# Gather stage of a graph and expert network: TensorE signals by drains instead of by its matmuls

## The chip, the cores and the metric

The kernel runs on one core of a Trainium2 chip. The metric is the device time of one execution in microseconds (us), lower is better. A core has five engines with queues of their own: TensorE (PE, matrix products), VectorE (DVE), ScalarE (ACT), GpSimd (POOL) and SyncE (SP, which issues DMAs). Engines tell each other of progress by semaphores: an instruction may add to one when it ends, and another engine waits until it has reached a value. A drain is an instruction that waits until everything ahead of it on its engine has ended; it may add to a semaphore too.

## The reference

Two graph convolutions over 12,500 nodes of 256 features with 200,000 edges and a self loop for each node, each followed by a batch norm, and then a mixture of six experts of which each row uses two. What concerns this case is the sum over edges in `gcn_conv`, which is computed twice:

```python
def gcn_conv(x, W, b, src, dst, n_nodes):
    loop = jnp.arange(n_nodes)
    s = jnp.concatenate([src, loop])
    d = jnp.concatenate([dst, loop])
    deg = jax.ops.segment_sum(ones, d, num_segments=n_nodes)
    dinv = jnp.where(deg > 0, jax.lax.rsqrt(deg), 0.0)
    norm = dinv[s] * dinv[d]
    xw = x @ W
    msg = xw[s] * norm[:, None]
    out = jax.ops.segment_sum(msg, d, num_segments=n_nodes)
    return out + b

# _L0_gnn_ref
out = gcn_conv(x, W1, b1, src, dst, N_NODES)
out = jax.nn.relu(batch_norm(out, gamma1, beta1))
out = gcn_conv(out, W2, b2, src, dst, N_NODES)
out = batch_norm(out, gamma2, beta2)
out = jax.nn.relu(out + identity)
# reference
x = x + _L0_gnn_ref(_layernorm(x, axis=-1), ...)
x = x + _L0_ffn_ref(_layernorm(x, axis=-1)[None], ...)[0]
```

## The kernel before

The rows, scaled by `dinv`, are first written to a table in memory (`messages`). Edges come sorted by their destination. They are cut into chunks of 128, and four chunks make a group, 416 groups to a layer. A group's destinations lie in a window of 64 nodes, so a group's sum is a 64 x 256 block. Layers run one after the other through the same code.

Five steps are spread over the engines, and each engine walks through the groups in its own loop:

- ACT copies the source numbers of eight chunks at a time into `idx_stage` (L735), double buffered. It waits until `chunks_used` shows that the eight chunks which used that buffer before are done (L733), and signals `stage_ready`.
- POOL issues one indirect DMA for each chunk (L612). It fetches 128 rows of 256 floats into one of the eight places of `ring`. Before each it waits until the chunk that held the place before has been used, counted one by one in `chunks_used` (L610). Its landing adds to the place's own semaphore `got`.
- PE multiplies each landed chunk by a one-hot matrix (128 x 64) that says which node of the window each edge belongs to (L1637); the four products of a group add up in one of two banks of `ps`. DVE makes the one-hot matrices two groups ahead (L1099).
- ACT copies a group's block out to `win_rows` (L746), after `chunks_used` has reached the group's last chunk, and signals `win_kept`.
- After the products of the *next* group PE transposes that block in two halves (`turn_window`, L1625 to L1629, with the transposes at L1535), and DVE adds it into the running sums `acc` at the window's place (L1110) after `win_turned`.

PE's order is thus: four products of group g, two transposes of group g - 1, four products of group g + 1. After every 16 groups (a stride) and in the middle of it, PE also does half a linear product `acc @ W` for a finished chunk of nodes (L1658). Nothing but these loops and the semaphores sets the order: there is no planner. DVE waits for `chunks_used` at whole groups (L1104), and SP's loads of `dinvT` (L519) wait for multiples of four.

Of the kernel before, what the change touches and what calls it, by code (L numbers as in the profile page):

```python
# [17 lines left out]
P = 128  # L18
# [4 lines left out]
CPG = 4  # L23
GE = EC * CPG
WIN = 64
# [22 lines left out]
def wait(eng, sem, value):  # L48

    if not isinstance(value, int) or value > 0:  # L50
        eng.wait_ge(sem, value)


def hold(eng):

    eng.nop(nofuse=True)
# [17 lines left out]
def gnn_moe(nc, N, E, x, src, dst, W1, b1, W2, b2, gamma1, beta1, gamma2, beta2,  # L74
# [38 lines left out]
    with ExitStack() as ctx:  # L113
        def sb(name, shape, dt=F32):
            return ctx.enter_context(nc.sbuf_tensor(name, shape, dt))

        def sem(name):
            return ctx.enter_context(nc.semaphore(name))
# [37 lines left out]
        win_rows = sb("win_rows", [WIN, 2, D])  # L156
        ps = ctx.enter_context(nc.psum_tensor("ps", [P, 8, 512], F32))
# [164 lines left out]
        stage_ready, chunks_used = sem("stage_ready"), sem("chunks_used")  # L322
        oh_fast, ev_fast = sem("oh_fast"), sem("ev_fast")
        win_kept, win_turned = sem("win_kept"), sem("win_turned")
# [60 lines left out]
        def strides(eng, fours, end, middle=None):  # L385


            per = STRIDE // 4

            def stride(g):  # L390
                at = 0
                if isinstance(g, int) and g == 0:
                    fours(0)
                    at = 1
                for upto, then in ((per // 2, middle), (per, end)):
                    if upto > at:
                        hold(eng)
                        with eng.Fori(at, upto) as i:
                            fours(g * per + i)
                        at = upto  # L400
                    if then:
                        then(g)

            for g in range(3):
                stride(g)
            if STRIDES > 3:
                with eng.Fori(3, STRIDES) as g:
                    stride(g)
# [3 lines left out]
        def last_banks(t):  # L412

            return 4 if t < STRIDES - 1 or (t - STRIDES) % 2 == 0 else 6
# [1117 lines left out]
        def _(pe):  # L1532
            def turn(out, in_, last_sem=None):
                n = in_.shape[0]
                return pe.transpose(out, in_, ident[0:n, 0:n])  # L1535
# [25 lines left out]
            def column_product(u, j, oh, at, start, stop):  # L1561

                return pe.matmul(deg_sums[:, at], oh_lo[u][:, j // 2, :, j % 2], oh[:, :, j], start=start, stop=stop)

            deg_zeros(True)
            with pe.Fori(0, DSTEPS // DBUF) as b:
                for n in range(DBUF // DBASE):
                    base = pe.value_load(base_i[0:1, bass.ds(b * (DBUF // DBASE) + n, 1)], min_val=0, max_val=NHI - 1)
                    for k in range(n * DBASE, (n + 1) * DBASE):
                        pe.wait_ge(deg_onehot, b * DBUF + k + 1)  # L1570
                        hold(pe)
                        for j in range(DCH):
                            last = column_product(k, j, oh_win[k], bass.ds(base, HWIN), False, False)
# [27 lines left out]
            for c in range(4):  # L1601
                last = pe.matmul(ps[0:NHI // 4, NT + 1, c * LOW:(c + 1) * LOW], counted_in.rearrange("p (h c) -> p c h", c=4)[:, c, :],
                                 ident[0:LOW, 0:LOW], start=True, stop=True)
# [6 lines left out]
            def aggregate(run):  # L1610

                done = run * GATHERS

                def product(j, s):
                    for k in range(KH):
                        last = pe.matmul(ps[:, k, 0:GWIN], slots[:, s, k * P:(k + 1) * P], onehot_gen[:, j, :],
                                         start=j == 0, stop=j == CPG - 1)
                    return last

                def landed(s, use):  # L1620
                    pe.wait_ge(got[s], 16 * (use + done // SLOTS + 1))

                def turn_window(g, u):
                    pe.wait_ge(win_kept, g + 1 + run * NG)
                    wait(pe, ev_fast, g - 1 + run * NG if not isinstance(g, int) or g > 1 else 0)  # L1625
                    hold(pe)
                    for k in range(KH):
                        last = turn(ps[:, 2 + u, k * WIN:(k + 1) * WIN], win_rows[:, u, k * P:(k + 1) * P])
                    last.then_inc(win_turned, 1)  # L1629

                def fast(i, q):
                    g, u = i * 4 + q, q % 2
                    pe.wait_ge(oh_fast, g + 1 + run * (NG + 2))
                    for j in range(CPG):
                        s = (q * CPG + j) % SLOTS
                        landed(s, i * 2 + (q * CPG + j) // SLOTS)
                        pe.matmul(ps[0:WIN, u, 0:D], onehot[:, u, j, 0:WIN], slots[:, s, :],  # L1637
                                  start=j == 0, stop=j == CPG - 1).then_inc(chunks_used, 1)
                    if not isinstance(g, int) or g > 0:
                        turn_window(g - 1, 1 - u)  # L1640

                def general(i, u):
                    g = i * 2 + u

                    for j in range(CPG):
                        landed(u * CPG + j, i)
                    hold(pe)
                    with pe.Fori(0, NW) as k:
                        s = g * NW + k
                        pe.wait_ge(oh_gen[run], s + 1)  # L1650
                        pe.wait_ge(ev_gen[run], s + 1)
                        for j in range(CPG):
                            last = product(j, u * CPG + j)
                        last.then_inc(mm_gen[run], 1)

                def lin_part(t, m, bank=4):
                    for k in range(KH):
                        last = pe.matmul(ps[:, bank + m, 0:CH], wconv[:, run, k, m * P:(m + 1) * P],  # L1658
                                         acc[:, k, bass.ds(t * CH, CH)], start=k == 0, stop=k == KH - 1)
                    return last  # L1660

                def lin_begin(t):

                    wait(pe, lin_scaled[run], t)
                    for m in range(KH - 1):
                        lin_part(t, m)

                def lin_finish(t):

                    lin_part(t, KH - 1).then_inc(lin_done[run], 1)  # L1670

                def lin(t):
                    lin_begin(t)
                    lin_finish(t)

                def fours(i):
                    for q in range(4):
                        fast(i, q)

                def stride_middle(g):  # L1680
                    if not isinstance(g, int) or g >= 2:
                        pe.wait_ge(ev_fast, g * STRIDE + run * NG)
                        lin_begin(g - 2)

                def stride_end(g):
                    if not isinstance(g, int) or g >= 2:
                        lin_finish(g - 2)

                with pe.If(bad == 0):
                    strides(pe, fours, stride_end, stride_middle)  # L1690
                    turn_window(NG - 1, (NG - 1) % 2)
                    pe.wait_ge(ev_fast, NG * (run + 1))

                    for t in range(STRIDES - 2, NCH):
                        wait(pe, lin_scaled[run], t if t == STRIDES - 2 else t - 1)
                        for m in range(KH):
                            last = lin_part(t, m, last_banks(t))
                        last.then_inc(lin_done[run], 1)
                with pe.Else():
                    with pe.Fori(0, NG // 2) as i:  # L1700
                        for u in range(2):
                            general(i, u)
                    pe.wait_ge(agg_done, run + 1)
                    lin(0)
                    with pe.Fori(1, NCH) as t:
                        lin(t)
# [200 lines left out]
```

## Time and profile before

| what | value |
|---|---|
| median of 3 runs | 6361.38 us (6357.77 to 6370.28) |
| the profiled execution's own time | 6359.47 us |
| its span | 6357.3 us |
| mean granted TensorE clock over the span | 0.716 of full speed |
| busy: PE, POOL, DVE, ACT | 69%, 54%, 29%, 19% |
| gathers L612: number, busy, mean | 3328, 3148.2 us, 946 ns |
| products L1637: matmul records, busy, mean | 6656, 2797.6 us, 544 ns |

One product in 32-bit floats stands in the trace as two matmul records, each with its weight load (PEld). Durations of PE are modelled, and the start of a record is the better mark. "Idle before, releaser" in a row is the time for which the engine stood still ahead of that row and what ended it; "issue" is time in which it waited for nothing that the profile shows, and "remote" a releaser that could not be found.

### The profile page before, as it was taken

The numbers are of one execution on the slowest core, as the hardware profiler recorded it, in microseconds if no ns is written. First come the engines' busy times: TensorE is split into PE (matmuls) and PEld (weight loads), VectorE is DVE, ScalarE is ACT, GpSimd is POOL, SyncE is SP. The second block draws the span as 40 slices with busy tenths as digits, with TensorE's granted clock in tenths as the row PEclk, the third lists the DMA queues.
The fourth block names the chain that finished last, engine by engine and source line by source line (L and its number), as shares of the span: only waits on it lengthen the run. The fifth ranks groups of instructions, "written<-read, shape, count | busy, mean of one in ns | idle before, by whom it ended". The sixth has DMA issues, their size and how long they took to land. (4 is left out here: it accounts for less than half of the span.)

```text
span 6357.3 us, 79555 instructions
## 1 busy us (share of the span) xinstructions
PE 4361.0 (69%) x15178; PEld 2133.3 (34%) x15179; DVE 1869.6 (29%) x6864; ACT 1189.6 (19%) x2762; POOL 3433.7 (54%) x3661
## 2 busy tenths in 40 slices
PE   4566776766667666656666666766666665569999
PEld 4322222222222222232222222222222223458888
DVE  7311111111111112251112112212111216656665
ACT  5100000000000000120000000000000005645554
POOL 0466666666666666556666666666666662321111
PEclk5667666666666667676676677667666777679999
DMA  4633333333333333243333333333333332321111
GB/s 115 204 106 89 87 89 88 88 89 89 88 88 89 88 88 88 77 123 88 89 89 87 88 90 88 88 88 89 87 88 87 87 88 72 108 80 50 48 49 45
DMA packets 261856, 564.41 MB, mean 89 GB/s; under 512 B 67263, under 2 KB 136225, under 8 KB 261794
## 3 DMA queue, kind: packets, MB, share of 16 engines
q0 software_dynamic: 171264, 466.46, 25.4%
q1 hardware_dynamic: 90530, 97.27, 5.4%
q8 instruction: 21, 0.34, 0.0%
q14 instruction: 41, 0.34, 0.0%
HBM read 503.39 MB, written 60.09 MB: 89 GB/s over the span
## 5 line engine op out<-in xcount | busy, mean ns | idle before, releaser
L612 POOL DMA_INDIRECT ring<-messages,idx_stage x3328 | 3148.2, 946 | 1875.5 <-issue 896.1
L1637 PE MATMUL ps<-ring,onehot_mem 128*64 128x256 f32 x6656 | 2797.6, 544 | 1252.1 <-DMA ring<-messages,idx_stage 606.5
L1637 PEld LDWEIGHTS ps<-ring,onehot_mem 128*64 128x64 f32 x6656 | 948.0, 180 | 2746.5 <-DMA ring<-messages,idx_stage 1626.4
L1110 DVE TENSOR_TENSOR acc<-acc,ps 128x128 f32 x832 | 239.8, 288 | 3796.3 <-remote 1851.6
L746 ACT ACTIVATE win_rows<-ps 64x256 f32<-64x256 f32 x832 | 312.8, 377 | 2176.0 <-PE ps L1637 1011.4
L1099 DVE TENSOR_SCALAR onehot_mem<-iota_bf,tables 128x64 f32<-128x64 bf16 x3344 | 641.0, 266 | 203.0 <-issue 150.1
L1535 PE MATMUL ps<-ident,win_rows 64*128 64x64 f32 x1664 | 336.5, 294 | 398.3 <-ACT win_rows L746 305.1
L735 ACT ACTIVATE idx_stage<-tables 128x8 int32 (+1 forms) x420 | 87.2, 208 | 2367.3 <-PE ps L1637 1078.5
L1535 PEld LDWEIGHTS ps<-ident,win_rows 64*128 64x128 f32 x1664 | 205.7, 173 | 895.8 <-issue 895.8
L1842 PE MATMUL ps<-acc 128*128 128x256 f32 x2048 | 466.2, 380 | 0.8 <-ACT acc L912 0.8
L671 POOL DMA_INDIRECT out_dram<-acc x128 | 127.8, 999 | 599.1 <-DVE acc L1488 415.3
L1842 PEld LDWEIGHTS ps<-acc 128*128 128x128 f32 x2048 | 384.3, 190 | 53.8 <-issue 1.2
L1658 PE MATMUL ps<-acc,wconv 128*128 (+1 forms) x448 | 280.2, 770 | 6.2 <-DVE rows_mem L1142 3.8
L1857 PE MATMUL ps<-acc 128*128 128x256 f32 x1024 | 231.9, 379 | 0.0
L1857 PEld LDWEIGHTS ps<-acc 128*128 128x128 f32 x1024 | 193.8, 189 | 27.7
L1459 DVE TENSOR_SCALAR acc<-ps,acc 128x256 f32<-128x256 f32 x256 | 123.6, 483 | 158.3 <-issue 80.8
L922 ACT ACTIVATE acc<-ps,acc 128x256 f32<-128x256 f32 x256 | 119.4, 466 | 227.8 <-PE ps L1842 218.0
L898 ACT ACTIVATE acc<-acc 128x1029 f32 x128 | 135.9, 1062 | 69.4 <-issue 69.4
L1535 PE MATMUL ps<-ident,rows_mem 112*128 112x112 f32 (+1 forms) x336 | 59.2, 339 | 124.6 <-DVE rows_mem L1309 114.2
L1658 PEld LDWEIGHTS ps<-acc,wconv 128*128 128x128 f32 x448 | 106.7, 261 | 91.2 <-issue 83.6
L1488 DVE SCALAR_TENSOR_TENSOR acc<-ps,acc 128x256 f32<-128x256 f32 x256 | 112.1, 479 | 13.1 <-PE ps L1857 4.7
L1488 DVE SCALAR_TENSOR_TENSOR acc<-acc 128x256 f32<-128x256 f32 x256 | 112.4, 481 | 6.6
(257 smaller groups left out, 2110.1 us busy)
## 6 DMA issues: line engine op xcount, KB each, us to landing
ring<-messages,idx_stage POOLq DMA_INDIRECT x3328
rows_mem<-in_x_dram SPq DMA_DIRECT2D x54, 448.0 KB, 4.2
acc<-routed_rows SPq DMA_DIRECT2D x64, 264.0 KB
messages<-dinvT SPq DMA_DIRECT2D x23, 448.0 KB, 6.2
dinvT<-in_x_dram SPq DMA_DIRECT2D x22, 448.0 KB, 4.4
messages<-ring SPq DMA_DIRECT2D x19, 448.0 KB, 3.2
dinvT<-dinv_row SPq DMA_DIRECT2D x28, 224.0 KB
messages<-rows_mem SPq DMA_DIRECT2D x14, 448.0 KB, 3.2
```

What stands on the lines that cost most here:

```text
L612: pool.indirect_dma_start(out=slots[:, s, :], out_offset=None, in_=t_dram[layer], in_offset=bass.IndirectOffsetOnAxis(ap=idx_stage[:, u, s ...
L671: pool.indirect_dma_start(out=out, out_offset=bass.IndirectOffsetOnAxis(ap=out_idx[:, u, b:b + 1], axis=0), in_=yrow[u][:, b, :], in_offse ...
L746: act.activation(win_rows[:, u, :], ps[0:WIN, u, 0:D], ACT.Copy).then_inc(win_kept, 1)
L898: act.activation(we[u][x][:, 0:EA].unsqueeze(1), wx[:, bass.ds(e, 1), 0:EA], ACT.Copy).then_inc(expert_a, 1)
L1099: last = dve.tensor_scalar(onehot[:, u, j, 0:WIN], iota_bf[:, 0:WIN], relT[:, bass.ds(g * CPG + j, 1)], None, ALU.is_equal)
L1110: dve.tensor_tensor(sums(w, WIN), sums(w, WIN), ps[:, 2 + u, 0:KH * WIN].rearrange("p (k w) -> p k w", k=KH), ALU.add).then_inc(ev_fast, 1)
L1488: last = dve.scalar_tensor_tensor(out=yrow[u][:, b, :], in0=terms[b], scalar=wsel[:, u, x, b:b + 1], in1=into[b], op0=ALU.mult, op1=ALU.add)
L1535: return pe.transpose(out, in_, ident[0:n, 0:n])
L1637: pe.matmul(ps[0:WIN, u, 0:D], onehot[:, u, j, 0:WIN], slots[:, s, :], start=j == 0, stop=j == CPG - 1).then_inc(chunks_used, 1)
L1658: last = pe.matmul(ps[:, bank + m, 0:CH], wconv[:, run, k, m * P:(m + 1) * P], acc[:, k, bass.ds(t * CH, CH)], start=k == 0, stop=k == KH - 1)
L1842: last = pe.matmul(ps[:, 1 + 2 * x + m, 0:TOK], w_of(u, x, layer, k, m * P, (m + 1) * P), rhs[:, k, :], start=k == 0, stop=k == KH - 1)
L1857: last = pe.matmul(ps[:, 5 + x, b * D:(b + 1) * D], h2T[x][:, k, b * P:(b + 1) * P], w_of(u, x, 2, k, 0, D), start=k == 0, stop=k == KH - 1)
```

## The change

In the gather loop the four products of a group and the second transpose no longer carry a semaphore. A drain behind the four products adds four to `chunks_used` at once, and a drain behind the two transposes adds one to `win_turned`. All waits and their values, and the order of all other instructions, stay as they were.

```diff
                     for k in range(KH):
-                        last = turn(ps[:, 2 + u, k * WIN:(k + 1) * WIN], win_rows[:, u, k * P:(k + 1) * P])
-                    last.then_inc(win_turned, 1)
+                        turn(ps[:, 2 + u, k * WIN:(k + 1) * WIN], win_rows[:, u, k * P:(k + 1) * P])
+                    pe.drain().then_inc(win_turned, 1)
...
                         pe.matmul(ps[0:WIN, u, 0:D], onehot[:, u, j, 0:WIN], slots[:, s, :],
-                                  start=j == 0, stop=j == CPG - 1).then_inc(chunks_used, 1)
+                                  start=j == 0, stop=j == CPG - 1)
+                    pe.drain().then_inc(chunks_used, CPG)
```

## Rows read from the trace of the kernel before

**Rows 1.** The page, part 1: busy us (share of the span) and instructions.
```profile
PE 4361.0 (69%) x15178; PEld 2133.3 (34%) x15179; DVE 1869.6 (29%) x6864; ACT 1189.6 (19%) x2762; POOL 3433.7 (54%) x3661
```

**Rows 2.** Timeline of POOL (start, duration, line, operation, [idle before]): first and last gathers.
```profile
215.88 1.30 POOL L612 DMA_INDIRECT ring<-messages,idx_stage  x1 [83.57 <-issue]
...
2679.98 0.95 POOL L612 DMA_INDIRECT ring<-messages,idx_stage  x1 [0.30 <-issue]
...
2788.80 0.97 POOL L612 DMA_INDIRECT ring<-messages,idx_stage  x1 [6.27 <-DMA messages<-rows_mem]
...
5256.71 0.94 POOL L612 DMA_INDIRECT ring<-messages,idx_stage  x1 [0.83 <-PE ps L1637]
```

**Rows 3.** Groups by line and form: count | busy, mean ns | idle before, releasers.
```profile
L612 POOL DMA_INDIRECT ring<-messages,idx_stage x3328 | 3148.2, 946 | 1875.5 <-issue 896.1 <-PE ps L1637 564.6 <-remote 390.9
```

**Rows 4.** Timeline of POOL around two stops.
```profile
1995.34 0.95 POOL L612 DMA_INDIRECT ring<-messages,idx_stage  x1 [0.31 <-issue]
2000.04 0.95 POOL L612 DMA_INDIRECT ring<-messages,idx_stage  x1 [3.75 <-PE ps L1637]
...
2003.82 0.95 POOL L612 DMA_INDIRECT ring<-messages,idx_stage  x1 [0.30 <-issue]
...
2018.82 0.95 POOL L612 DMA_INDIRECT ring<-messages,idx_stage  x1 [0.30 <-issue]
2023.52 0.94 POOL L612 DMA_INDIRECT ring<-messages,idx_stage  x1 [3.75 <-PE ps L1637]
```

**Rows 5.** Timeline of PE around the first of these stops.
```profile
1993.15 1.11 PE L1637 MATMUL ps<-ring,onehot_mem 128*64 128x256 f32 x2 [0.18 <-DMA ring<-messages,idx_stage]
1994.19 0.47 PE L1535 MATMUL ps<-ident,win_rows 64*128 64x64 f32 x2
1995.61 3.67 PE L1637 MATMUL ps<-ring,onehot_mem 128*64 128x256 f32 x8 [0.94 <-issue]
2000.36 0.44 PE L1535 MATMUL ps<-ident,win_rows 64*128 64x64 f32 x2 [1.08 <-ACT win_rows L746]
```

**Rows 6.** Timeline of ACT in the same stretch.
```profile
1999.57 0.21 ACT L735 ACTIVATE idx_stage<-tables 128x8 int32 x1 [8.95 <-PE ps L1637]
1999.74 0.38 ACT L746 ACTIVATE win_rows<-ps 64x256 f32<-64x256 f32 x1
2000.30 0.38 ACT L746 ACTIVATE win_rows<-ps 64x256 f32<-64x256 f32 x1 [0.18 <-issue]
...
2008.07 0.38 ACT L746 ACTIVATE win_rows<-ps 64x256 f32<-64x256 f32 x1
```

**Rows 7.** Timeline of DVE in the same stretch.
```profile
2001.09 0.29 DVE L1110 TENSOR_TENSOR acc<-acc,ps 128x128 f32 x1 [0.50 <-PE ps L1535]
```

**Rows 8.** Timeline of PE and its weight loads (PEld) after that stop.
```profile
2005.38 2.31 PE L1637 MATMUL ps<-ring,onehot_mem 128*64 128x256 f32 x4 [0.18 <-issue]
...
2006.57 0.29 PEld L1637 LDWEIGHTS ps<-ring,onehot_mem 128*64 128x64 f32 x2 [0.90 <-DMA ring<-messages,idx_stage]
...
2014.08 0.65 PE L1637 MATMUL ps<-ring,onehot_mem 128*64 128x256 f32 x2 [0.48 <-DMA ring<-messages,idx_stage]
```

**Rows 9.** Timelines of POOL, PE and DVE in the routing stage.
```profile
5392.98 0.94 POOL L655 DMA_INDIRECT routed_rows<-dinvT,tables  x1 [0.30 <-issue]
...
5390.74 0.48 PE L1788 MATMUL ps<-dinvT 112*112 112x105 bf16 x7
...
5395.87 0.28 DVE L1379 TENSOR_TENSOR dinvT<-ps,dinvT 112x120 f32<-112x120 f32 x1 [4.89 <-remote]
```

**Rows 10.** Timelines of PE and ACT in the expert stage.
```profile
5651.50 1.09 PE L1535 MATMUL ps<-ident,acc 128*128 128x128 f32 x4 [34.99 <-DVE acc L1467]
...
5652.68 0.60 ACT L912 ACTIVATE acc<-ps 128x512 f32<-128x512 f32 x1 [17.53 <-PE ps L1535]
```

**Rows 11.** Line L1658 by stretch: PE busy, PEld busy, clock, DMA share, GB/s.
```profile
216.00:2681.00 2465.00, 122.01 (x188) 45.00 (x188) 0.68 0.32 91
2789.00:5258.00 2469.00, 125.63 (x188) 46.60 (x188) 0.69 0.31 88
```

## The prediction

> **What bounds the kernel now.** I read the page's busy shares first: TensorE (PE) leads with 69%, GpSimd (POOL) has 54%, and neither share tells a bound [rows 1]. The chain of waits, followed back from the end, reaches only the routing and expert stages, so the gather stage has to be read from its own timeline. The gathers run from 215.88 to 2679.98 in the first layer and from 2788.80 to 5256.71 in the second, 2464.1 + 2467.9 = 4932.0 us or 78% of the span of 6357.3 [rows 2]. That is 832 groups at 5.93 us.
>
> What paces a group? POOL issues four gathers for it. Between two stops they start every 1.25 us: 15 steps from 2000.04 to 2018.82 are 18.78 us, an instruction of 0.95 and a gap of 0.30 [rows 4]. Four are 5.0 us, so an unstopped POOL would need 2 x 1663 x 1.25 = 4157.5 us for both layers. The other 4932.0 - 4157.5 = 774.5 us are stops. The grouped row for L612 shows who ends them: matmul L1637 ends 564.6 us of POOL's idle time and "remote" (a releaser that the trace does not resolve) 390.9 [rows 3]; their sum of 955 still includes the regular gaps of 0.30 before those gathers.
>
> One stop in detail. POOL starts a gather at 1995.34 and the next only at 2000.04, after 3.75 us of waiting for L1637 [rows 4]. The products of one group end at 1993.15 + 1.11 = 1994.26, those of the next at 1995.61 + 3.67 = 1999.28 [rows 5]. ScalarE (ACT), which needs only the signal of the first of the two for its index copy and its copy of the group, starts these at 1999.57 and 1999.74 after 8.95 us of idleness, and copies the second group at 2000.30 [rows 6]. The first signal was 5.3 us late, the second about 1. Both become visible together once POOL has stopped. Just after a stop signals are quick: products that end at 2005.38 + 2.31 = 2007.69 let ACT go at 2008.07 [rows 6, 8]. After 16 gathers POOL stops again, until 2023.52 [rows 4].
>
> Is that PE's work or its signal? In the routing stage, where POOL issues a batch of indirect DMAs whose last starts at 5392.98, the L1788 products end at 5390.74 + 0.48 = 5391.22, and VectorE (DVE), which waits for them in L1379, goes at 5395.87, 4.65 us later [rows 9]. In the expert stage the transposes end at 5651.50 + 1.09 = 5652.59 and ACT goes at 5652.68, 0.09 later [rows 10]. So the signal attached to a matmul gets late while POOL issues indirect DMAs in a row, and comes free when they pause. In the gather stage that closes a circle: POOL runs until the ring's known places are used up, stops, the signals come, it runs again.
>
> **The change, part by part.** No engine instruction moves. Four signals on products and one on a transpose go, per group; two drains, each with one signal, come. 832 x 2 = 1664 drains, all on PE.
>
> *Coarser freeing.* ACT and DVE wait for whole groups, the index copies for two, SP's loads of dinvT for multiples of four; they see no difference. Only POOL waited chunk by chunk. A group now runs in the ring from signal to signal: gap 0.30, three further starts 3.75, then start of the last gather to its weight load 2006.57 - 2003.82 = 2.75 [rows 4, 8], one product 1.11 at the lower clock [rows 5] (0.65 at the higher [rows 8]), the drain, and the signal's way, for which I take the 0.29 from the turn's end, 2000.36 + 0.44, to DVE at 2001.09 [rows 5, 7]. That is 8.20 plus a drain. The ring holds two groups and POOL needs 10.0 for both, so freeing by fours costs nothing while a drain and PE's lateness stay below 1.8.
>
> *The drains on PE.* The trace shows no drain in use. Below, each costs 0.07: a turn starts at 1994.19, 0.07 before the product ahead ends at 1994.26 [rows 5], and that overlap goes. It could also be below nothing if five fewer signals themselves relieve PE. Above, by the nearest row, the restart after a wait is added: ACT's copy ends at 1999.74 + 0.38 = 2000.12 and the turn it releases starts at 2000.36, 0.24 later [rows 5, 6], so 0.31. I take 0.3, nearer to the row of a wait: that row shows PE starting with nothing loaded ahead, as I expect it behind a drain. Queued behind a drain are the turn, the next group's weights and the layer's linear product, and DVE's addition waits for the turn. A group then costs PE 3.67 for products back to back [rows 5], 0.44 for the turn and 0.6 for drains: 4.71 at the lower clock, under POOL's 5.0. The granted clock is 0.68 and 0.69 in the two stretches, a mix of the levels 1.2 and 2.4 GHz, so this is the dear side.
>
> *What is late next.* The linear product L1658 takes 122.01 + 125.63 = 247.64 us in 376 records, four to a half: 94 halves of 2.63 [rows 11]. Each holds PE for longer than the ring's slack of 1.8 - 0.3 = 1.5, so I leave 94 x 1.1 = 103 us of stops, and another 50 for groups in which PE is still catching up (4.71 against 5.0 leaves it 0.29 a group).
>
> *Sum.* 774.5 - 103 - 50 = 621 us saved. From the profiled execution's 6359.47 (2.2 outside its span; 1.9 below the median of 6361.38) that gives 5738, rounded to 5740.
>
> The step on which all this rests is that a drain's signal is quick where a matmul's is late. Bounds: quick as the 0.29 above, or late as the 5.3 of [rows 5, 6]. I take quick, since the rows show lateness only on signals that matmuls themselves carry, while ACT's copy at 2000.12 released PE within 0.24 in the middle of the gathers.
>
> The Trainium skill speaks to this on the page "PSUM — Partial Sum Buffer", section "Engine vs sequencer instructions": a signal attached to a matmul fires when that instruction completes, and a drain waits until the engine is wholly idle. By that rule a drain could only signal later than the matmul it replaces, and the change would cost something; the 5.3 and 4.65 us above disagree with the first half in this kernel. The page "Perfetto Trace Analysis", section "Sequencer-only Instruction (DRAIN, etc)", has a drain's signal pushed by the sequencer, another sender than the matmul; no row here shows it.
>
> **The rivals.**
> 1. *The drain's signal is held like the matmul's* (slower). For: nothing in the trace shows a PE signal from another sender during gathers, so the hold may lie on PE's way out. Against: other engines' signals pass. Now a run reaches 16 gathers because single chunks are freed before the hold sets in. With fours a run ends sooner: 12 gathers and a stop are 11 x 1.25 + 4.70 = 18.45, or 6.15 a group, +0.22 x 832 = +183: 6545. With eight it is 13.45, 6.73 a group, +666: 7025. It decides as soon as a run is shorter than about 15, where 5 x 14 + 18.8 is 5.93 x 15.
> 2. *PE becomes the bound.* Each drain would have to cost more than (5.0 - 4.11) / 2 = 0.44 at the lower clock; at 0.7 a group takes 5.51, 0.42 less than now, 350 saved: 6010. For: the turn is now overlapped and PE has little room. Against: gaps on PE fit the landing of gathers, and back-to-back work is followed by the higher clock in parts of these stretches.
> 3. *Matmul signals are on time as a rule* and POOL's stops come from something else that stays (slower): 832 x 0.6 = 499 us of drains lie mostly in PE's gaps; if a fifth is exposed, +100: 6460. Against it stand [rows 9, 10]. It is the way in which the Trainium skill's page "PSUM — Partial Sum Buffer", cited above, would have it.
> 4. *No change*: what the prompt signals give, coarser freeing takes. It needs stops of 0.93 a group to remain: 6360.
>
> **How the numbers follow.** Forecast 0.60 (own range 5590, where every stop goes, to 5950); PE-bound 0.08; no change 0.05; held drain 0.20; signals on time 0.07. This kernel's runs lie 0.2% apart, so a change under 0.2% can't be told. The first two are faster, 0.68; the third is the same, 0.05; the last two are slower, 0.27. The range goes from 5590 to 6550, which takes in the held drain with runs of 12 and leaves out its worst ending and little below.
>
> **What would show it.** Right: gathers 1.25 apart through most of both layers, a layer of about 2150 us, POOL's idle time ended by L1637 and "remote" down to a few hundred; ACT's copies within 0.5 us of a group's end, evenly 5 us apart; PE's idle time still ended by landings. Wrong: ACT's copies in pairs with 5 us holes and POOL stopping after 8 or 12 gathers (rival 1), or POOL waiting a little at each group with PE always busy (rival 2).

## The result and the profile after

The changed kernel takes 6459.71 us (median, 6453.63 to 6466.24) against 6364.31 for the kernel before in the same comparison: 1.015 of its time, 95% interval 1.0138 to 1.0161. It is slower by 1.5%, where 5740 us and "faster" had been forecast. The profiled execution took 6465.31 us.

The page, part 1, of the kernel after (busy us, share of the span, instructions); it answers to [rows 1]:

```profile
PE 4095.0 (63%) x15178; PEld 2286.1 (35%) x15179; DVE 1875.8 (29%) x6864; ACT 1193.3 (18%) x2762; POOL 3433.2 (53%) x3661
```

The counts are the same. PE lost busy time (its mean granted clock is 0.739 instead of 0.716, in both a mix of 1.2 and 2.4 GHz), its weight loads gained 153 us, and the rest kept theirs. The gathers of the two layers now span 2514.1 and 2515.6 us, 5029.8 instead of 4932.0 [rows 2]: of the 106 us by which the span grew (6463.2 instead of 6357.3), 98 are in the gather stage. The groups by line there, which answer to [rows 3] (count | busy, mean ns | idle before, releasers):

```profile
L612 POOL DMA_INDIRECT ring<-messages,idx_stage x3328 | 3148.3, 946 | 1975.6 <-issue 1004.5 <-PEq L1639 964.8 <-DMA messages<-rows_mem 6.3
```

POOL's stops did not go: 964.8 us of its idle time are now ended by PE's queue (PEq), by the drain of L1639, where matmuls and "remote" had ended 955. The waits of the changed kernel (us in all, times, longest) show who else stands behind the drains:

```profile
DVE acc L1110 <- PEq L1629: 3132.6, 602, 9.8
ACT win_rows L746 <- PEq L1639: 2025.5, 333, 11.7
ACT idx_stage L735 <- PEq L1639: 1637.2, 293, 10.1
...
PEld ps L1637 <- DMA ring<-messages,idx_stage: 369.3, 457, 2.3
```

ACT still waits up to 11.7 us for a group that PE needs 4 us for. The last row matters most. In the kernel before it was:

```profile
PEld ps L1637 <- DMA ring<-messages,idx_stage: 1626.4, 1703, 3.1
```

PE's weight loads waited 1626.4 us for landings then, so PE stood ready for the rows; after, 369.3. PE is now itself behind. The drains' own lines (count, shortest/median/longest ns, first and last start):

```profile
L1639 PEldq DRAIN  x832: 670/3645/6177, 225.1 to 5364.9; - x167
...
L1629 PEldq DRAIN  x832: 272/447/5353, 232.4 to 5369.2; - x167
```

A drain behind two short transposes, median 0.45 us, can take 5.35. One such place, 2006 to 2018 us, on PE, on POOL and on ACT (start, duration, ..., [idle before <-releaser]):

```profile
2006.31 0.31 PE L1535 MATMUL ps<-ident,win_rows 64*128 64x64 f32 x2 [0.23 <-issue]
2011.80 3.65 PE L1637 MATMUL ps<-ring,onehot_mem 128*64 128x256 f32 x8 [5.19 <-issue]
2016.74 0.31 PE L1535 MATMUL ps<-ident,win_rows 64*128 64x64 f32 x2 [1.30 <-issue]
```

```profile
2006.33 0.94 POOL L612 DMA_INDIRECT ring<-messages,idx_stage  x1 [0.30 <-PEq L1639]
...
2012.57 0.94 POOL L612 DMA_INDIRECT ring<-messages,idx_stage  x1 [0.30 <-issue]
2017.31 0.94 POOL L612 DMA_INDIRECT ring<-messages,idx_stage  x1 [3.79 <-PEq L1639]
```

```profile
2006.21 0.38 ACT L746 ACTIVATE win_rows<-ps 64x256 f32<-64x256 f32 x1 [3.85 <-PEq L1639]
2016.71 0.21 ACT L735 ACTIVATE idx_stage<-tables 128x8 int32 x1 [10.12 <-PEq L1639]
```

By their record the transposes are over at 2006.62; the drain behind them begins at 2006.32 and ends at 2011.50, and only then do the next products start. The last of their four gathers had started at 2007.57; with the 2.75 us from a gather's start to its weight load in [rows 4, 8], I estimate that their rows were there by 2010.3, and most of them long before. PE is idle for 5.19 us, where before it went on to the next products while a signal was late [rows 5, 6]. The drain behind those products ends at 2016.54, 1.1 us after the last of them and 4 us after the start of POOL's last gather (2012.57). So it looks as if the *end* of PE's work, as PE reports it, is kept back while POOL gathers, and not only the signal that a matmul carries; a drain waits for that end with all of PE behind it. POOL still gathers at 2011.32 and 2012.57, so this hold ended without a pause of POOL.

Counted over all 1664 drains: 1219 end within 0.3 us of the last matmul, as a rule 0.02 after it; 445 end later ("held", below), and their delays add up to 1255 us. Before, no instruction of PE waited for those ends directly. PE's queue is not slow as such: between the first and the last gather of each layer none of its other 4015 recorded instructions takes more than 0.23 us. Counted over the starts of gathers: stops of more than 2 us beyond the pace were 193 before (548 us in all) and are 290 after (805 us), mostly after 8 or 12 gathers where it was 12 to 16.

### The profile page after: what moved, and what is told of

It is laid out like the page before. It is cut to its first block and busy times, and to the rows that moved or that the text cites. A ratio compares the mean times of both kernels' runs of the same rounds, so it can differ in the third digit from the quotient of the medians.

```text
span 6463.2 us, 81219 instructions
## 1 busy us (share of the span) xinstructions
PE 4095.0 (63%) x15178; PEld 2286.1 (35%) x15179; DVE 1875.8 (29%) x6864; ACT 1193.3 (18%) x2762; POOL 3433.2 (53%) x3661
## 5 line engine op out<-in xcount | busy, mean ns | idle before, releaser
L1637 PE MATMUL ps<-ring,onehot_mem 128*64 128x256 f32 x6656 | 2489.3, 529 | 809.6 <-issue 633.7
L1637 PEld LDWEIGHTS ps<-ring,onehot_mem 128*64 128x64 f32 x6656 | 1108.8, 185 | 1863.2 <-issue 1375.6
L1535 PE MATMUL ps<-ident,win_rows 64*128 64x64 f32 x1664 | 312.7, 279 | 1152.6 <-issue 1146.9
```

## The experiments

Lines of experiments shift against those of the kernel before; operations and tiles tell which they are. In the expectations H is the theory that the ends of PE's work are withheld from everyone while POOL gathers in a row, P that a drain simply has a price, C that freeing by fours is what costs; other letters are explained there. "Ratio" is against the kernel before on the same chip, with its 95% interval.

### Which part of the change costs

**Drain behind the products only.** The transposes keep their own signal:

```diff
-                                  start=j == 0, stop=j == CPG - 1).then_inc(chunks_used, 1)
+                                  start=j == 0, stop=j == CPG - 1)
+                    pe.drain().then_inc(chunks_used, CPG)
```

> Only the drain behind a group's four products stands, with its signal of four; the transposes carry their signal as before. Theory H (while POOL issues gathers in a row, the completion of matmuls is held back from everyone, a drain as well as a semaphore, so a drain adds that PE itself stands still through the hold): most of the loss of 95 us, since this drain waits more than its plain 0.02 us in 300 of 832 cases in the changed kernel: 6420 to 6450. Rival P (a drain costs PE its plain price, overlap and restart, on each of its 1664 instances, and no more): half of the loss, near 6412. Rival C (freeing by fours is the cost): all of it, near 6460.

Measured: 6430.3 us, ratio 1.0123 (1.0106 to 1.0140), as H had it. 320 of 832 drains are held, 1281 us in all.

**Drain behind the transposes only.** The products keep a signal each:

```diff
-                        last = turn(ps[:, 2 + u, k * WIN:(k + 1) * WIN], win_rows[:, u, k * P:(k + 1) * P])
-                    last.then_inc(win_turned, 1)
+                        turn(ps[:, 2 + u, k * WIN:(k + 1) * WIN], win_rows[:, u, k * P:(k + 1) * P])
+                    pe.drain().then_inc(win_turned, 1)
```

> Only the drain behind the transposes stands; each product carries its own signal as before. H: a smaller part, 6375 to 6410, since this drain is held in 145 of 832 cases. P: the other half, near 6412. C: nothing, near 6364.

Measured: 6650.15 us, ratio 1.0463 (1.0445 to 1.0480), the dearer half by far, and dearer alone than both drains together. H (6375 to 6410), P and C all missed it. 333 of its drains are held, 2028 us in all, single ones for 10.

**Both drains without a signal**, all signals on the matmuls as before:

```diff
+                    pe.drain()   # behind the transposes
...
+                    pe.drain()   # behind the four products
```

> Both drains stand but signal nothing; every product and the second transpose carry their signal as before. P: the whole loss, near 6460. H: PE stands still in holds as in the changed kernel, while places are freed one by one: 6400 to 6450. C: no change, 6364.

Measured: 6645.59 us, ratio 1.0472 (1.0451 to 1.0493). The same two drains as in the change, and three times its loss; they are held for 1774 us. So the loss is no fixed price of a drain, and P is out. H's range (6400 to 6450) missed too. Over the four kernels with drains, held time and loss are 1255 us and 1.5%, 1281 and 1.2%, 1774 and 4.7%, 2028 and 4.6%: more held time goes with more loss, but not in proportion. The two kernels that free places by fours lose little. Why is open: 12 gathers is the commonest run before a stop of over 2 us in all four, so shorter runs are not shown to be the reason.

This kernel also shows what is late, since here the products carry their signals and a drain stands right behind them. In 271 groups that drain ends more than 1 us after the last product, 4.5 in the median. In 270 of these ACT, which goes by the signal, starts its copy between 1.4 us before and 0.4 us after the end of the drain. The matmul's signal and the drain come free together.

**Freeing by fours alone**: the last of four products signals all four, no drain.

```diff
+                        last = pe.matmul(ps[0:WIN, u, 0:D], onehot[:, u, j, 0:WIN], slots[:, s, :],
+                                         start=j == 0, stop=j == CPG - 1)
+                    last.then_inc(chunks_used, CPG)
```

> No drain. The last product of a group signals four, the first three nothing; transposes as before. C: the whole loss, near 6460. H: a part at most, 6364 to 6410, as POOL has fewer known places when a hold sets in, yet PE goes on. P: no change, 6364.

Measured: 6359.15 us, ratio 1.0009 (1.0000 to 1.0019). Coarser freeing costs less than 0.2%, as the forecast had it.

### What keeps the ends back

**Rows by SyncE instead of POOL's gathers.**

```diff
+                        sp.dma_start(slots[:, s, :], t_dram[layer][s * P:(s + 1) * P, :]).then_inc(got[s], 16)
...
-            gathers(L1)
```

> Left out: which rows are fetched. SyncE loads 128 consecutive rows (the same eight blocks over and over) into each place, with the waits that POOL's gather had; POOL issues nothing in the gather stage. The bytes, the landing signals and PE's work stay. If the hold comes from POOL's handling of indirect DMAs, matmul signals come within 0.1 us of the end throughout and PE paces the stage at 4.1 to 4.8 us a group: 4850 to 5450 in all. If it comes from the traffic of the landing rows, signals stay late by several us.

Measured: 3448.97 us, 0.5427 of the time before, far under the 4850 to 5450 expected: PE's granted clock is 0.99 from 330 to 1300 us, nearly all at 2.4 GHz, and a group takes 2.1 us. This kernel leaves out which rows are fetched, and SyncE's loads of `dinvT` lose their wait for PE. Timelines of PE and of ACT in that kernel:

```profile
1001.00 1.94 PE L1656 MATMUL ps<-ring,onehot_mem 128*64 128x256 f32 x8
1002.88 0.34 PE L1554 MATMUL ps<-ident,win_rows 64*128 64x64 f32 x2
```

```profile
1003.07 0.38 ACT L765 ACTIVATE win_rows<-ps 64x256 f32<-64x256 f32 x1 [1.50 <-PE ps L1656]
```

The products end at 1002.94, ACT copies at 1003.07, and so it goes on, group after group. With the same signals on the same matmuls nothing is late once POOL issues nothing: all 832 copies of ACT start within 0.7 us of the end of their products, where in the kernel before 466 start more than 1 us after it, up to 9.2. Nor is it the mere traffic of the rows, as DMA moves 207 GB/s from 330 to 1300 us, against 91 and 88 before [rows 11].

**POOL cut loose.** It waits only for its own landings; PE multiplies a constant block, so that it reads nothing that POOL overwrites:

```diff
-                        wait(pool, chunks_used, c0 + s - SLOTS + 1 + done)
+                        wait(pool, got[s], 16 * (i * 2 + u + done // SLOTS))
...
-                        pe.matmul(ps[0:WIN, u, 0:D], onehot[:, u, j, 0:WIN], slots[:, s, :],
+                        pe.matmul(ps[0:WIN, u, 0:D], onehot[:, u, j, 0:WIN], relT[:, 0:D],
```

> The kernel before, with POOL cut loose: each gather waits only for the landing of the gather that used its place before, and its row numbers are the first two sets of eight, copied once. PE still waits for each landing but multiplies a constant block of a table instead of the ring's rows, so the sums of the two layers are left out. Theory H: POOL issues 1664 gathers 1.25 apart, 2080 us a layer; PE gets hardly anything signalled in that time (a few groups), and does its 416 groups afterwards at the pace of the kernel in which SyncE loads the rows, 2.43 us a group or 1010 us: 3090 a layer, about 7600 in all (from 6600 if the hold lets go every 20 us). Rival R: POOL itself stops after 12 to 16 gathers though nothing waits for it, a layer stays near 2460, 6300 to 6400. If neither, and signals are prompt as soon as POOL never waits for PE: a layer of 2100, 5600.

Measured: 7583.28 us (one run), where H said about 7600 and its rival (R: the stops are POOL's own) 6300 to 6400. The copies of L745 on ACT, one for each group, while POOL gathers and after its last gather of the layer at 2557 us (us, ACT busy (count), granted clock, DMA share, GB/s):

```profile
330.00:2550.00 2220.00, 40.39 (x108) 0.55 0.33 95
2560.00:3390.00 830.00, 113.61 (x301) 0.97 0.05 15
```

108 groups in 2220 us, 20.6 us each, and then 301 in 830, 2.8 each. PE's timeline in the middle of the gathers, and ACT's there and behind their end:

```profile
1066.68 3.67 PE L1636 MATMUL ps<-tables,onehot_mem 128*64 128x256 f32 x8 [5.92 <-issue]
```

```profile
1059.80 0.38 ACT L745 ACTIVATE win_rows<-ps 64x256 f32<-64x256 f32 x1 [22.82 <-remote]
1087.10 0.38 ACT L745 ACTIVATE win_rows<-ps 64x256 f32<-64x256 f32 x1 [26.92 <-issue]
1115.15 0.38 ACT L745 ACTIVATE win_rows<-ps 64x256 f32<-64x256 f32 x1 [27.68 <-issue]
...
2572.80 0.38 ACT L745 ACTIVATE win_rows<-ps 64x256 f32<-64x256 f32 x1 [1.76 <-PE ps L1636]
```

PE is through with that group at 1070.35, and ACT may copy it at 1087.10, 16.8 us later. So PE's ends are late while POOL gathers, whether POOL waits for PE or not. POOL itself needs 2339.2 us for a layer's 1664 gathers, not 1663 x 1.25 = 2079, though it waits for landings of eight gathers earlier only: some 260 us a layer stay here with no wait for PE. Of both layers' 520 us, 376 are in stops of over 0.5 us that no wait ended, and 81 in such that a landing ended. POOL's own queue is slow in this run. Its instructions that wait for a semaphore, without the wait itself (count, shortest/median/longest ns), in the kernel before and in this one:

```profile
L56 POOLq EVENT_SEMAPHORE  x3555: 17/17/1300, 214.9 to 6355.5; - x198
```

```profile
L56 POOLq EVENT_SEMAPHORE  x3555: 2/228/2087, 216.9 to 7579.1; - x198
```

Most gathers still start 1.25 us apart, so one slow instruction between two of them costs little. At the end of POOL's loop, after 16 gathers, several follow each other, and 100 of this run's 213 stops of over 0.5 us beyond the pace are there. Whether fetching the same 16 sets of rows again and again plays a part is not shown.

**Gathers further apart.** Behind each gather POOL fills a small tile (128 x 8 numbers, and 128 x 192 in a second kernel) and waits for it:

```diff
+                        pool.memset(pace_mem[:, :], 0.0).then_inc(pace, 1)
+                        wait(pool, pace, c0 + s + 1 + done)
```

> The kernel before, and behind each gather POOL fills 128 x 8 numbers of its own and waits for that, so that gathers start further apart; I estimate 1.40 to 1.60 us, from POOL's 0.14 us for a fill of that size and its gap of 0.30. With POOL cut loose a gather took 2339.2 / 1663 = 1.41 us on average though it is issued every 1.25. Theory B (backlog: what a gather sets off needs about 1.41 us on a path that the ends of PE's work share; at 1.25 it falls behind and everything waits its turn, from 1.45 on it doesn't): PE's signals prompt, no stops, the stage takes 3326 x the pace: at 1.45 4823 us, 6250 in all, at 1.60 5322, 6750. Theory S (a switch: gathers in a row withhold PE's ends at any pace until POOL pauses): runs of at most 16 and stops of 3.45 remain, (16 x pace + 3.45) / 16 a gather: at 1.45 5540, 6970 in all, at 1.60 6040, 7460.

> The same with a fill of 128 x 192 numbers; I estimate a pace of 1.60 to 1.85 us. Theory B: prompt signals and no stops, 3326 x the pace: at 1.70 5654, 7080 in all. Theory S: with stops of 3.45 in 16, at 1.70 6370, 7800. If both paced kernels come out at 3326 x their own pace with prompt signals, the backlog begins between 1.25 and the shorter pace.

Measured: 8051.45 us (ratio 1.2787, 1.2764 to 1.2810) and 8559.31 (1.3594, 1.3565 to 1.3623). The paces came out at 1.97 and 2.12 us, beyond my estimate. 3326 x 1.966 = 6539 us are most of the 6627 that the gathers of the first of the two span; the rest is mainly a start-to-start distance of 4.5 us after every 106th gather, whose cause is open. Timelines of POOL, of PE and of ACT in the first of the two:

```profile
2008.70 0.95 POOL L614 DMA_INDIRECT ring<-messages,idx_stage  x1 [0.83 <-PE ps L1642]
2009.65 0.12 POOL L618 MEMSET pace_mem<- 128x8 f32 x1
2010.69 0.95 POOL L614 DMA_INDIRECT ring<-messages,idx_stage  x1 [0.92 <-PE ps L1642]
```

```profile
2019.27 1.11 PE L1642 MATMUL ps<-ring,onehot_mem 128*64 128x256 f32 x2 [0.88 <-DMA ring<-messages,idx_stage]
```

```profile
2020.50 0.38 ACT L751 ACTIVATE win_rows<-ps 64x256 f32<-64x256 f32 x1 [7.05 <-PE ps L1642]
```

The last product of the group ends at 2020.38 and ACT goes at 2020.50, in a row of gathers that goes on; none of the 832 copies is later than 0.7 us. So it is not that gathers in a row withhold at any pace until POOL stops for PE (theory S); in this kernel they withhold nothing. Whether the distance does it, or the fill and POOL's wait for it, no run separates.

**The fill once a group.**

```diff
+                        if s % 4 == 3:
+                            pool.memset(pace_mem[:, :], 0.0).then_inc(pace, 1)
+                            wait(pool, pace, i * 4 + u * 2 + s // 4 + 1 + done // 4)
```

The kernel before with it, the changed kernel with it, and the kernel before with a fill behind every second gather:

> The kernel before, with the small fill and its wait behind every fourth gather only, that is once a group. From the paced kernel a gather with the fill takes 1.93 us, so a group is issued in 3 x 1.25 + 1.93 = 5.68 us, 1.42 a gather. Theory B (backlog of about 1.41 us a gather): the backlog hardly grows, so at most short holds; without stops the stage takes 832 x 5.68 = 4726 us instead of 4932, that is 0.968 of the time before. Rival, that only a pause long enough for a landing lets anything through: stops as before on top of the fills, (16 gathers in 4 x 5.68 + 3.45 = 26.2, 1.64 a gather) 5440 us, ratio 1.08.

> The changed kernel with the same fill once a group. Theory B: its drains lose their holds (1255 us of them in the changed kernel), and it comes out with the kernel above within 1%, ratio 0.96 to 0.98. Rival: the drains stay held in runs of gathers, ratio 1.08 or more.

> The kernel before with the fill behind every second gather: 1.25 + 1.93 = 3.18 for two, 1.59 a gather. Theory B: no hold at all, stage 1664 x 3.18 = 5290 us, 6650 to 6720 in all. Rival as above: stops on top, 16 gathers in 25.4 + 3.45, 1.80 a gather, 6000 us, 7400 in all.

Measured: 6351.74 us (ratio 0.9996, 0.9987 to 1.0006), 6361.91 (1.0017, 1.0007 to 1.0027), and 6948.27 (one run; 1.66 us a gather, dearer than estimated). The gain of theory B (0.968) did not come, nor the loss of its rival (1.08): counted over the starts of gathers, a fill costs 0.75 us and not 0.68, and 1.2 in 227 places, most of them ends of POOL's loop: 756 us in all, nearly as much as the stops that it replaces (774.5). But the changed kernel's loss is all but gone, 1.5% to 0.2%. Its drains and its biggest wait of PE, in the drains' view and the view of waits:

```profile
L1645 PEldq DRAIN  x832: 668/1138/5312, 225.2 to 5261.1; - x167
...
L1635 PEldq DRAIN  x832: 272/445/3365, 232.4 to 5263.6; - x167
```

```profile
PEld ps L1643 <- DMA ring<-messages,idx_stage: 1788.7, 1978, 3.2
```

The median drain behind products fell from 3645 to 1138 ns, the held time of all drains from 1255 to 294 us, and PE is back at waiting for landings. POOL's gathers take as long here as in the kernel before, 1.48 us each on average, so PE has no more room than there. With most of the hold taken away, two drains a group cost 0.2%: the loss of the change is the hold.

**Empty instructions as a brake.** 6, 14, 20 and 28 of POOL's empty instructions behind each gather:

```diff
+                        [hold(pool) for _ in range(14)]
```

> The kernel before with six empty instructions of POOL's sequencer behind each gather, so that gathers start further apart than 1.25 us. If the hold comes from gathers that follow each other this closely, matmul signals come on time and POOL stops little: the layer then lasts 1664 times the new spacing (at 1.45 us 2410, at 1.6 us 2660). If the hold doesn't depend on the pace, stops remain and the time rises by the full extra spacing: over 6600 at 1.45 us.

> The kernel before with 14 empty sequencer instructions behind each gather (with six they vanished beside the gather and the pace stayed 1.25). I estimate 0.03 to 0.06 us each and some 0.65 us of room, so the pace stays 1.25 or rises to 1.45. Theory B (backlog): the stage takes 3326 x the pace, plus stops only while the pace is under about 1.41: between 4750 and 4930 us, ratio 0.97 to 1.00. If a pace between 1.3 and 1.45 still has holds and stops, what the path needs is more than 1.41 us a gather.

> The same with 20: pace 1.25 to 1.75. Theory B: where the pace is 1.42 to 1.48, no holds and 4720 to 4920 us, ratio 0.967 to 1.00; above it 3326 x the pace, up to 1.14.

> The same with 28: pace 1.30 to 2.2. Theory B: 3326 x the pace without holds where it is above 1.42, ratio 0.97 to 1.4.

Measured: ratios 1.0002, 1.0000, 0.9999 and 0.9998. The pace stayed at 1.25 us in the traces of all four, so they say nothing on the pace at which the hold begins. If the pace alone decides, it lies between 1.25 and 1.97, as no even pace in between was reached. The 1.48 us that a gather took on average with the fill once a group don't narrow this: the kernel before, with its stops, has the same average and has the hold.

### Can the hold be waited out?

**A ring of 16 places**, with four sets of row numbers:

```diff
-        slots = ring[:, 0:SLOTS * D].rearrange("p (s f) -> p s f", s=SLOTS)
+        places = [mem[:, n * D:(n + 1) * D] for mem in (ring, rows_mem) for n in range(SLOTS)]
```

> The kernel before, signals on matmuls, no drain, but 16 places for landed chunks instead of 8 (eight of them in memory that the gather stage leaves idle) and four index buffers instead of two. If a hold on matmul completions ends by itself while POOL goes on gathering (H1), POOL rides it out on the extra places: up to 770 us of stops go, 5590 to 5800. If a hold ends only when POOL pauses (H2), runs get longer by about 8 gathers and each still ends in a stop of 3.5 us: about 5.5 us a group, 6000 to 6100. If the stops had nothing to do with places (rival), 6360.

Measured: 6352.92 us, ratio 0.9996 (0.9986 to 1.0006). That is the 6360 of the rival, and neither H1 nor H2. ACT's longest wait for PE grew from 13 to 21 us, and PE stopped longer for one-hot matrices and for copies. POOL's stops stayed at 769 us. PE could still run only one to two groups ahead, so this run shows that places alone gain nothing, not that the stops have nothing to do with them.

**Four groups deep**: 16 places, four one-hot buffers, four banks, transposes by pairs four groups later; and the same with the fill once a group.

```diff
-                    if not isinstance(g, int) or g > 0:
-                        turn_window(g - 1, 1 - u)
+                    if q % 2 == 0 and (not isinstance(g, int) or g > 3):
+                        turn_windows(g - 4, q)
```

> As the ring of 16 places, and besides four one-hot buffers instead of two, four banks for products instead of two, four buffers of win_rows, and the transposes in pairs, in front of the products of four groups later; signals on the matmuls as before. PE can then run almost four groups ahead of the last signal that got out, where it could run one to two. Theory H (the ends of PE's work are withheld from everyone while POOL gathers in a row, until it pauses): POOL's stops come from places that can't be known to be free; after a pause some 8 gathers still see prompt signals, then 16 places follow, so runs of about 24 gathers, 23 x 1.25 + 4.7 = 33.45 per 24, 1.394 a gather, 3328 x 1.394 = 4639 instead of 4932: about 6070 (between 5950 and 6250, since PE must also catch up). Rival R (the stops belong to POOL's own indirect DMAs, which sustain no more than 16 in a row, whatever stands behind them): runs of 12 to 16 as before, 6355 within 15.

> The kernel four groups deep with the fill behind every fourth gather. Theory B: PE can wait out what short holds are left, so POOL is issue-bound: 832 x 5.68 = 4726 us, ratio 0.965. If holds and VectorE's slow stretches stay, no better than the kernel four groups deep without fills (0.997).

Measured: 6341.35 us, ratio 0.9972 (0.9962 to 0.9982), and 6330.90, 0.9967 (0.9954 to 0.9979). Both are 0.3% below the kernel before and can't be told from each other; the second is 1.8% below the changed one (0.9967 / 1.015). Neither brought what had been forecast, H's 6070 for the first and theory B's 0.965 for the second. The first lies within R's 6355 and its 15 us, but not for R's reason: with POOL cut loose, where R would have had stops after at most 16 gathers, runs of 64 and 80 stand without a stop of over 2 us. DVE's and PE's timelines of the first tell why:

```profile
2019.89 0.29 DVE L1121 TENSOR_TENSOR acc<-acc,ps 128x128 f32 x1 [7.58 <-issue]
2029.05 0.29 DVE L1121 TENSOR_TENSOR acc<-acc,ps 128x128 f32 x1 [8.87 <-issue]
```

```profile
2029.48 0.66 PE L1557 MATMUL ps<-ident,rows_mem 64*128 64x64 f32 x4 [12.04 <-DVE acc L1121]
```

Here PE waits 12 us for two additions of DVE, and DVE waits for nothing: between the two its queue holds the load of a window's number and a few checks, each of which takes 0.7 us there. So DVE is slow as well while POOL gathers.

## Why the prediction was wrong

**The step that failed** is "The step on which all this rests is that a drain's signal is quick where a matmul's is late". The signal is indeed quick: a drain ends at 2016.54 and ACT goes at 2016.71. But the drain itself ends late, up to 5.1 us after the last matmul, and in 445 of 1664 cases by more than 0.3. What [rows 5, 6] show as a late signal was a late end, and I took the signal's sender to be what differs. The reason that I gave, that only signals on matmuls had been seen late, could not tell the two apart, since before nothing but a matmul's signal ever depended on that end. Nor did the row that I set against it, ACT's copy at 2000.12 that released PE within 0.24, stand in the middle of the gathers: POOL had stopped since 1996.29 and went on at 2000.04 [rows 4]. The 0.29 that I took for a signal's way comes from the same moment. A drain turns a lateness that before only others felt into idle time of PE.

**The 774.5 us of stops, 621 of them saved**, fell with it: the stops are 872 us now. And it is doubtful that the 774.5 were ever all to be had: with POOL cut loose it still lost 520 us beyond its pace.

**Coarse freeing at no cost**: right, 1.0009 without drains. **A drain at 0.3 us** (0.07 to 0.31): right in size where nothing is held, at 0.32. In the changed kernel with the fill once a group the drain of L1645 ends at 2008.99 and the transposes behind it start at 2009.29, as PE's timeline has it:

```profile
2006.66 2.31 PE L1643 MATMUL ps<-ring,onehot_mem 128*64 128x256 f32 x4 [0.16 <-DMA ring<-messages,idx_stage]
2009.29 0.45 PE L1541 MATMUL ps<-ident,win_rows 64*128 64x64 f32 x2 [0.32 <-issue]
```

The Trainium skill's page "PSUM — Partial Sum Buffer", section "Engine vs sequencer instructions", has a drain wait until the engine is wholly idle; the 0.02 us between the last matmul and the end of an unheld drain agree. By it the change could only cost, as the prediction says, and so it came. Its other half, that a signal on a matmul fires on completion, may hold to the letter too, if it is completion that is late: the end of a matmul's record is modelled, and I read it as completion. No run here shows when the work itself is done.

**The linear product's 103 us and the 50 of catching up** can't be judged: the state in which they were to appear never came.

**The rivals.** Rival 1 (the drain is held like the matmul) is what happened, with a chance of 0.20: POOL stops after 8 and 12 gathers, as its sign said, and ACT sits idle for 10 us at a time. Its 6545 was too high by 85 us: a stop of over 2 us costs 2.8 us beyond the pace on average (805 / 290), where it took the 3.45 of one stop (4.70 - 1.25). Its mechanism was incomplete: it had the drain's signal held, and not PE standing still behind it. Rival 3 named 6460, the measured time, by luck: its reason was that signals are on time as a rule, and in the kernel before 466 of 832 copies of ACT come more than 1 us after their group. Rival 2 (PE as the bound) did not come: PE's share fell.

## What to carry to other kernels

Before a late signal is moved to another sender, ask whether the signal is late or the event; an instruction that waits for the event on the same engine takes the lateness into that engine. One engine cut loose from its waits shows in one run who holds whom up. In a loop like this one, count each round trip between PE and another engine at several microseconds while POOL gathers back to back. Depth alone did not buy that back here: four groups of it gave 0.3%.

## What the runs showed of the hardware

While POOL issues indirect DMAs 1.25 us apart, ends of PE's work become visible late, by 16.8 us in the place shown where POOL was cut loose; 1.97 us apart, with a fill between them, they come in 0.12 there and in 0.7 at most. DVE's queue slows down at the same time. The line of the window's number (L1107 before, L1112 in the paced kernel), shortest/median/longest ns of one, in the kernel before and in the one paced to 1.97 us:

```profile
L1107 DVEq ALU_OP  x612: 3/40/1382, 278.2 to 5266.0; - x153
```

```profile
L1112 DVEq ALU_OP  x612: 40/40/40, 299.2 to 6957.6; - x153
```

An instruction of 40 ns takes about 0.7 us in 21 of 612 cases, and others on DVE, SyncE and, cut loose, POOL do so too. Between the first and the last gather of each layer, the recorded instructions of the queues that take 0.5 us or more, without drains and DMA issues:

| kernel | PE | ACT | DVE | SyncE | POOL |
|---|---|---|---|---|---|
| before | 0 of 4019 | 43 of 4200 | 462 of 10926 | 34 of 134 | 1 of 7337 |
| POOL cut loose | 0 of 1041 | 4 of 750 | 111 of 2815 | 52 of 134 | 2231 of 4141 |
| paced to 1.97 us | 0 of 4022 | 0 of 4205 | 0 of 10964 | 0 of 134 | 0 of 12308 |

What POOL's gathers share with these queues is not settled. Each time in this document is of an execution that was recorded, and records of signals are missing where ends are late: of the 3328 signals on products 2579 are recorded in the kernel before, and none is missing in the one paced to 1.97 us. So the way that the records take may be what is full; a run without recording would tell, and there was none. The Trainium skill's page "NOTIFIC — the notification-queue block", section "7.1 Overflow: three behaviours, one of which stalls the engine", says that the inner stages of the path for such records hold their senders back rather than lose a record; no run here shows whether that is at work.
